# Two attention layers on eight cores: the QKV bias moved into the weights, rotation and high and low parts read from PSUM, and full-height, full-width TensorE operands

## The chip, the cores and the metric

The kernel runs on all 8 cores of one Trainium2 chip. Each core holds one image and computes both layers for it alone; the cores exchange nothing. The metric is the device time of the slowest core in microseconds (us). Lower is better.

## The reference

Eight images of 16 x 16 tokens with 192 channels go through two transformer layers with 12 heads of 16 channels.

```python
# layer 0
qkv = norm(x) @ w_qkv.T + b_qkv;  q, k = rotate(q), rotate(k)      # x1*cos - x2*sin, x2*cos + x1*sin
x = x + gamma_1 * (softmax(q*scale @ k.T) @ v @ w_proj.T + b_proj)  # attention over all 256 tokens
x = x + gamma_2 * (gelu(norm(x) @ w_fc1.T + b_fc1) @ w_fc2.T + b_fc2)
# layer 1: windows of 14 x 14 in an image padded to 28 x 28, relative positions in the scores
attn = q*scale @ k.T + rel_h(q) + rel_w(q)
x = x + (softmax(attn) @ v @ proj_w + proj_b);  x = x + mlp(norm(x))
```

All arithmetic is float32. In the benchmark the QKV biases are zero vectors, but the kernel has to add them.

## The kernel before

A core keeps its 256 tokens in two tiles (t = 0, 1) of 128 partitions. The program is written by hand, engine by engine, with semaphores; each engine works through its own list in the written order, so an instruction that waits holds up everything behind it on that engine.

**The order on TensorE (L1018 to L1098).** For each layer: `transpose_tokens` (L786) turns the normalised tokens, `project_qk` (L798) makes queries and keys in banks 1 and 2, `transpose_stacks` (L812) turns the stacked operands, `scores` (L872) makes the scores whose row maxima DVE takes (`maxima`, L390), `transpose_maxima` (L897) turns the maxima, `scores_T` (L910) makes the transposed scores with the maxima subtracted, which ACT exponentiates (`probabilities`, L576), `weighted_values` (L928) multiplies them by the values, then come the projection (`project`, L972) and the perceptron (`hidden`, `down`, L987 and L1001). Layer 1 has `relative_products` (L828) ahead of its scores and `padding_products` (L857) among them. Between the parts `keep_clock` (L1013) issues matmuls of a tile of ones that nobody reads; the table `WARM` (L55) says how many at each place, for layer 0 and layer 1.

**Stacks.** A query is held as a high and a low part, in a stack of 64 rows for each head (high, low, high, padding), and a key likewise; products of such float32r operands add up to a float32 product. ACT makes the high parts (`high_part`, L528), DVE the low parts (`low_part`, L340). In layer 0 two heads stand in the upper and lower 64 rows of a tile (`QP`, `KP`, L132; `operands`, L866), so a matmul of the scores uses 64 of the 128 rows of the array. In layer 1 rows 64 to 127 hold the relative terms and a matmul uses all 128 rows.

**Queries and keys.** DVE adds the bias and moves the product from PSUM to SBUF (`queries_keys`, L320). In layer 0 the rotation follows: DVE multiplies by the cosines (`rotate`, L329), POOL by the sines (`sine_half`, L650), DVE adds the two (`rotated`, L335).

**Relative products.** For each of 7 blocks of queries (`rel_block`, L240) TensorE multiplies the 64-row query stacks by 64 x 32 tables `RW`: 30 matmuls by image row (L849, mostly of 168 columns) and 86 by image column (L851, 24 or 36 columns each in most cases, 168 in two and 48 in two), 116 in all. ACT and DVE write the high and low part of the result into rows 64 to 127 of `QT`.

**POOL** raises variances to the power -1/2 (`inverse_deviation`, L645), fills the pads of the stacks, issues one DMA, scales weights (L690 to L702), splits `W1` of both layers into high and low parts (`split_fc1`, L678), and splits the relative and padding tables (`split_tables`, L704). This list runs in the order of L752 to L779.

**Loads.** SP issues x, the constants, the ones table and then every weight (L271 to L284); ACT issues the QKV weights and bias of layer 0 (L590 to L592).

Of the kernel before, what the change touches and what calls it, by code (L numbers as in the profile page):

```python
# [17 lines left out]
ALU = mybir.AluOpType  # L18
# [8 lines left out]
WS = 14  # L27
# [27 lines left out]
WARM = {"load": (10, 0), "qkv": (0, 1), "stack": (8, 0), "second": (0, 0), "scores": (0, 6),   # L55
# [16 lines left out]
def build(nc, d, out):  # L72
    ctx = ExitStack()
    with ctx:
# [9 lines left out]
        def sharing(name, shape, dt):  # L84

            with ExitStack() as other:
# [15 lines left out]
        WQ0, WQ1 = each("WQ0", [P, 3 * C]), each("WQ1", [C1, 3 * C])  # L102
        b_qkv = each("b_qkv", [P, 3 * C])
        WP = each("WP", [P, 2, C])
        W1 = each("W1", [P, 2, F])
        WF = each("WF", [P, 4, F], dt=F32R)
# [5 lines left out]
        RW = sb("RW", [ST, 2 * WS, RB], F32R)  # L112
# [11 lines left out]
        xn = each("xn", [P, 2, C], 2 * LAYERS)  # L124
        XG = each("XG", [P, 2, NT], 2 * LAYERS)
        XH = each("XH", [P, 2, NT], dt=F32R)
        XL = each("XL", [P, NT], dt=F32R)
        QK = each("QK", [P, 2, 2 * C])
# [30 lines left out]
        loads = ("x", "consts", "wq0", "wq1", "bq0", "bq1", "wp0", "wp1", "wf0", "wf1", "w20", "w21", "bias0", "bias1",  # L159
                 "ones", "hot", "rw", "pad")  # L160
        in_ = {n: sem(f"in_{n}") for n in loads}
        (warm, cleared, sine_signed, pads_set, layer_scaled, down_scaled, wf_high, wf_split, rw_high, rw_split,
         pad_high, pad_split, ones_set) = (sem(n) for n in ("warm", "cleared", "sine_signed", "pads_set", "layer_scaled",
                                                  "down_scaled", "wf_high", "wf_split", "rw_high", "rw_split",
                                                  "pad_high", "pad_split", "ones_set"))
# [4 lines left out]
        qk_mm, qk_done, v_mm, v_done = sem("qk_mm"), sem("qk_done"), sem("v_mm"), sem("v_done")  # L170
# [63 lines left out]

        def rel_parts(ap):

            return ap[:, :, 0:RB].rearrange("p h (a j) -> p h a j", a=2)[:, :, :, 0:WS]
# [11 lines left out]
        def put_bank(l, keys, b, part, copy):  # L249

            src = bank[STACK_BANKS[keys][b]][:].rearrange("p (m t) -> p m t", m=2)
            if part is None:
                return copy((KP if keys else QP)[:, 2 * b:2 * b + 2, :], src)
# [13 lines left out]
        def _(sp):  # L267
# [4 lines left out]
            load("consts", consts[:], d["consts"])  # L272
            load("ones", ONEf[:], d["one"])
            for l in range(LAYERS):
                if l:
                    load("wq1", WQ0[l][:], d["wqkv1"][0:P])
                    load("wq1", WQ1[l][:], d["wqkv1"][P:C])
                    load("bq1", b_qkv[l][:], d["bqkv1"].broadcast_to([P, 3 * C]))
# [13 lines left out]
        def _(dve):  # L292
# [27 lines left out]
            def queries_keys(l, t):  # L320
                dve.wait_ge(qk_mm, 2 * l + t + 1)
                if l == 0 and t == 0:
                    dve.wait_ge(in_["bq0"], 16)
                elif t == 0:
                    dve.wait_ge(in_["bq1"], 16)
                v.tensor_tensor(QK[l][:, t, :], bank[QK_BANK[t]][:, 0:2 * C], b_qkv[l][:, 0:2 * C], ALU.add)\
                    .then_inc(qk_done, 1)
# [893 lines left out]
```

## Time and profile before

| | |
|---|---|
| median of 2 runs | 135.15 us (134.42 to 135.89) |
| the profiled execution | 134.89 us |
| its span on the slowest core (core 1) | 133.1 us |
| spans of the eight cores | 122.7 to 133.1 us |
| TensorE busy | 121.6 us (91%) |
| DVE, ACT, POOL busy | 62.0, 48.1, 48.1 us |
| granted TensorE clock, mean of core 1 | 0.782 |

The span goes from a core's first to its last instruction; the 1.8 us between 133.1 and 134.89 lie around it. The granted clock is a share of 2.4 GHz: 1.00 is the upper of the two levels and 0.50 is 1.2 GHz. A busy TensorE says little by itself, since at the lower level the same matmul is busy about twice as long.

### The profile page before, as it was taken

The page shows a single profiled execution, that of the slowest core. Times are in us where ns is not written, and L with a number is a line of the kernel's source. Part 1 is how long each engine was busy: PE and PEld are TensorE (multiplying, and loading weights), DVE is VectorE, ACT ScalarE, POOL GpSimd, SP SyncE. Part 2 cuts the span into 40 slices and gives each one's busy share as a digit, 9 for nine tenths or more (in the row PEclk, how much of TensorE's full clock was granted, in tenths as well). Part 3 has the DMA queues.
Part 4 walks back from the last instruction along what each step waited for, and adds up shares of the span by engine and source line. Part 5 has one row for each costly group of instructions (what it writes and reads, how often), then busy time and mean ns, then how long its engine had stood idle before and what let it go on. Part 6 is the DMA issues. An engine that isn't in the chain of part 4 may idle for free.

```text
span 133.1 us, 2028 instructions; the slowest of 8 cores (122.7 to 133.1 us)
## 1 busy us (share of the span) xinstructions
PE 121.6 (91%) x778; PEld 94.4 (71%) x778; DVE 62.0 (47%) x158; ACT 48.1 (36%) x101; POOL 48.1 (36%) x60
## 2 busy tenths in 40 slices
PE   6579977999999999996999899999999999997992
PEld 6422666766765654984999459897979976684991
DVE  5353499955240101367105569653578501568002
ACT  0080144011455341503443259541032776603430
POOL 0094599998999950006002400000022220115000
PEclk9965589755555555699999999955555999999999
DMA  3999999993000000000000000000000000000001
GB/s 76 211 131 139 334 294 272 258 335 134 0 0 0 2 0 5 0 0 0 0 5 0 2 0 0 5 0 0 0 0 5 0 2 0 0 5 0 0 0 59
DMA packets 3625, 7.57 MB, mean 57 GB/s; under 512 B 352, under 2 KB 2016, under 8 KB 3616
## 3 DMA queue, kind: packets, MB, share of 16 engines
q1 hardware_dynamic: 2464, 5.93, 16.5%
q10 hardware_dynamic: 368, 0.74, 3.7%
q0 software_dynamic: 784, 0.79, 2.6%
q8 instruction: 6, 0.10, 0.3%
q14 instruction: 3, 0.02, 0.1%
HBM read 7.25 MB, written 0.20 MB: 56 GB/s over the span
## 4 chain that ended last, share of the span: by engine, by line
PE 76%; DVE 12%; DMA 3%; ACT 2%; issue 2%; POOL 2%; POOLq 0%; DVEq 0%
PE bank L1016 8%; PE bank L924 7%; PE bank L893 7%; PE bank L796 6%; PE bank L795 6%; PE bank L1009 6%; PE bank L998 5%; PE bank L925 5%; PE bank L943 4%; DMA X<-in_x 3%; PE bank L824 3%; PE bank L851 3%; PE bank L849 3%; PE bank L946 2%; POOL rstd L648 2%
## 5 line engine op out<-in xcount | busy, mean ns | idle before, releaser
L1016 PE MATMUL bank<-ones 128*128 128x128 f32 x158 | 28.3, 327 | 1.0 <-DVE ones L457 1.0
L1016 PEld LDWEIGHTS bank<-ones 128*128 128x128 f32 x158 | 24.6, 232 | 4.8 <-issue 3.7
L395 DVE TENSOR_REDUCE smax<-bank 128x2 f32<-128x392 f32 (+1 forms) x24 | 13.8, 620 | 8.7 <-PE bank L893 8.7
L580 ACT ACTIVATE PT<-bank 128x452 f32<-128x452 f32 x24 | 12.5, 548 | 13.8 <-PE bank L925 13.6
L648 POOL TENSOR_TENSOR rstd<-veps,half 128x1 f32<-128x1 f32 x8 | 4.3, 553 | 32.5 <-DVE veps L308 32.5
L925 PE MATMUL bank<-mT,ONE 64*128 64x196 f32 (+3 forms) x48 | 13.8, 349 | 0.0
L925 PEld LDWEIGHTS bank<-mT,ONE 64*128 64x128 f32 (+1 forms) x48 | 10.9, 267 | 0.0
L998 PE MATMUL bank<-XH,WF 128*128 128x256 f32 x48 | 9.7, 304 | 1.3 <-DVE XH L443 1.2
L415 DVE TENSOR_TENSOR den<-bank,pw 128x8 f32<-128x8 f32 x6 | 1.0, 167 | 19.6 <-PE bank L957 19.5
L519 ACT ACTIVATE QT<-bank 64x512 fp32r<-64x512 f32 (+4 forms) x14 | 7.4, 559 | 5.6 <-PE bank L851 3.8
L725 POOL TENSOR_TENSOR D<-PREL,Mx 128x48 f32<-128x48 f32 (+1 forms) x2 | 0.9, 486 | 23.4 <-DVE Mx L368 23.4
L796 PE MATMUL bank<-WQ,XG 64*128 64x384 f32 (+1 forms) x16 | 9.1, 667 | 0.0
L1009 PE MATMUL bank<-W,GT 128*128 128x192 f32 x48 | 9.1, 325 | 0.0
L525 ACT ACTIVATE XG<-bank,consts 128x128 f32<-128x128 f32 (+1 forms) x8 | 3.7, 458 | 14.4 <-PE bank L790 14.4
L924 PE MATMUL bank<-QT 64*128 64x196 f32 (+1 forms) x24 | 8.8, 489 | 0.0
L682 POOL TENSOR_SCALAR WF<-W 128x768 fp32r<-128x768 f32 x4 | 8.6, 2151 | 0.5 <-DMA W<-in_w 0.5
L795 PE MATMUL bank<-WQ,XG 128*128 128x384 f32 (+1 forms) x16 | 8.7, 645 | 0.0
L998 PEld LDWEIGHTS bank<-XH,WF 128*128 128x128 f32 x48 | 7.3, 188 | 2.0 <-issue 1.5
L638 ACT ACTIVATE GT<-bank,consts 128x256 f32<-128x256 f32 x12 | 5.7, 476 | 7.7 <-PE bank L998 7.3
L454 DVE TENSOR_TENSOR Y<-bank,XB 128x192 f32<-128x192 f32 x4 | 1.4, 358 | 14.2 <-PE bank L1009 14.2
L1009 PEld LDWEIGHTS bank<-W,GT 128*128 128x128 f32 x48 | 7.6, 189 | 0.0
L588 ACT ACT_TABLE_LOAD x4 | 5.1, 1283 | 6.7 <-DMA consts<-in_consts 6.7
(118 smaller groups left out, 226.5 us busy)
## 6 DMA issues: line engine op xcount, KB each, us to landing
W<-in_w SPq DMA_DIRECT2D x2, 768.0 KB, 16.2
W<-in_w SPq DMA_DIRECT2D x2, 576.0 KB, 17.7
bias<-in_bias SPq DMA_DIRECT2D x2, 384.0 KB, 14.0
KT<-in_hot POOLq DMA_DIRECT2D x1, 768.0 KB, 18.7
WP<-in_wproj SPq DMA_DIRECT2D x2, 192.0 KB, 13.4
WQ<-in_wqkv ACTq DMA_DIRECT2D x1, 288.0 KB, 5.0
b_qkv<-in_bqkv ACTq DMA_DIRECT2D x1, 288.0 KB, 9.9
WQ<-in_wqkv SPq DMA_DIRECT2D x1, 288.0 KB, 14.5
```

Source lines behind the costliest of these rows:

```text
L395: v.tensor_reduce(smax[t][l][:, i // 2, ODD * (i % 2):ODD * (i % 2) + 2], bank[S_BANKS[u % 3]][:, 0:2 * keys].rearrange("p (h k) -> p h k" ...
L519: return a.activation(dst, src, ACT.Copy)
L580: a.activation(PT[:, h, :], bank[ST_BANKS[h % len(ST_BANKS)]][:, 0:SROW], ACT.Exp).then_inc(p_exp, 1)
L682: last = g_.tensor_scalar(WF[l][:, 2 * r, :], W1[l][:, r, :], 1.0, None, ALU.mult)
L795: mm(o, XG[2 * l][:, 0, tok], WQ0[l][:, cols], start=True, stop=False)
L796: return mm(o, XG[2 * l][0:C1, 1, tok], WQ1[l][:, cols], start=False, stop=True)
L893: last = mm(bank[S_BANKS[u % 3]][:, keys * j:keys * j + keys], q[:, P * t:P * t + P], k[:, 0:keys], start=True, stop=True)
L924: mm(o[:, at:at + queries], k[:, P * c:P * c + P], q[:, 0:queries], start=True, stop=False)
L925: last = mm(o[:, at:at + queries], ONE[rows, j, :], mT[rows, g, 0:queries], start=False, stop=True)
L998: last = mm(o, weights, x, start=n == 0, stop=n == len(steps) - 1)
L1009: last = mm(bank[DOWN_BANK[t]][:, 0:C], GT[:, j, P * t:P * t + P], W2[l][:, j, :], start=j == 0, stop=j == MT - 1)
L1016: mm(bank[k][:, 0:P], ones[:], ones[:], start=True, stop=True)
```

## The change

The diff does six things.

1. The QKV bias becomes a 65th row of the second weight tile, multiplied by a row of ones in the tokens. `b_qkv`, `QK` and the copy of queries and keys to SBUF go. In layer 1 the high and low parts read PSUM; low parts wait for the high part of the keys of the same tile.
2. In layer 0 DVE does the whole rotation: two sine halves and the cosines from PSUM, then the sum. POOL's `sine_half` goes.
3. The constants are loaded first on ACT's queue. SP issues x and waits for its landing before it issues anything else.
4. Layer 0's scores use 128 rows: every head has its own `KP` tile, whose other 64 rows POOL sets to zero at the start, against the tile `QP` of two heads. Filling `KP` takes two copies of 64 rows for each bank where one copy of 128 rows was enough.
5. The relative products use all 128 rows and 128 columns of weights: four consecutive 32-column tables for each matmul, of which the first 32 output rows are used. POOL clears the rows and columns that hold nothing.
6. POOL's list is changed: `W1`'s high part of layer 1 and the high part of `RW` come by two further DMAs that POOL issues; three memsets are added; the low part of the padding table moves to DVE, ahead of layer 0's `normalise(0, 0)`, where it waits for POOL. `WARM` goes from 10 to 14 at "load" and from 0 to 2 at "qkv".

```diff
-WARM = {"load": (10, 0), "qkv": (0, 1), "stack": (8, 0), ...
+WARM = {"load": (14, 0), "qkv": (2, 1), "stack": (8, 0), ...
-        RW = sb("RW", [ST, 2 * WS, RB], F32R)
+        RW = sb("RW", [P, 2 * WS + P // RB - 1, RB], F32R)
+        KP = sb("KP", [P, NH, NT], F32R)
-        QP, KP = QT[:, 0:PAIRS, :], QT[:, PAIRS:NH, :]
+        QP = QT[:, 0:PAIRS, :]
...
+            if l == 0 and keys == 0:
+                return [None] if (b % 2 == 0) == act else []
             if l == 0:
-                return [None] if ((b + keys) % 2 == 0) == act else []
+                return [0] if act else [1]
...
+        def queries_keys(l, t, keys):
+            return heads((bank[QK_BANK[t]] if l else QKR[:, t, :])[:, C * keys:C * keys + C])
...
             load("x", X0[:], d["x"])
-            load("consts", consts[:], d["consts"])
+            sp.wait_ge(in_["x"], 16)
             load("ones", ONEf[:], d["one"])
...
             def rotate(t):
-                dve.wait_ge(qk_done, t + 1)
-                v.tensor_tensor(heads(QKC[:, t, :]), heads(QK[0][:, t, :]),
-                                cos_t[:, t:t + 1, :].broadcast_to([P, 2 * NH, HD]), ALU.mult).then_inc(cos_done, 1)
-            def rotated(t):
+                n = HD // 2
+                dve.wait_ge(qk_mm, t + 1)
+                qk = heads(bank[QK_BANK[t]][:, 0:2 * C])
+                for k in range(2):
+                    v.tensor_tensor(heads(QKS[:, t, :])[:, :, n * k:n * k + n], qk[:, :, n - n * k:HD - n * k],
+                                    sin_t[:, t:t + 1, n * k:n * k + n].broadcast_to([P, 2 * NH, n]), ALU.mult)\
+                        .then_inc(sin_done, 1)
+                v.tensor_tensor(heads(QKC[:, t, :]), qk, cos_t[:, t:t + 1, :].broadcast_to([P, 2 * NH, HD]), ALU.mult)\
+                    .then_inc(cos_done, 1)
+                dve.wait_ge(sin_done, 2 * t + 2)
                 dve.wait_ge(cos_done, t + 1)
-                dve.wait_ge(sin_done, 2 * t + 2)
                 v.tensor_tensor(QKR[:, t, :], QKC[:, t, :], QKS[:, t, :], ALU.add).then_inc(rope_done, 1)
             def low_part(l, t, keys):
-                src = heads((QK[l] if l else QKR)[:, t, C * keys:C * keys + C])
-                dve.wait_ge(high[keys], 2 * l + t + 1)
+                src = queries_keys(l, t, keys)
+                dve.wait_ge(high[1 if l else keys], 2 * l + t + 1)
...
+            def padding_table_low():
+                dve.wait_ge(in_["consts"], 16)
+                dve.wait_ge(in_["pad"], 16)
+                dve.wait_ge(pad_high, 1)
+                v.scalar_tensor_tensor(PAD[2 * HD:3 * HD], PADf[2 * HD:3 * HD], KSCALE,
+                                       PAD[2 * HD:3 * HD].bitcast(F32), ALU.mult, ALU.subtract).then_inc(pad_split, 1)
...
-                queries_keys(l, 0)
                 if l == 0:
                     rotate(0)
-                    queries_keys(l, 1)
-                    rotated(0)
                     rotate(1)
-                else:
-                    low_part(l, 0, 0)
-                    queries_keys(l, 1)
-                if l == 0:
-                    low_part(l, 0, 0)
-                    rotated(1)
+                low_part(l, 0, 0)
                 low_part(l, 0, 1)
...
+                if l == 0:
+                    padding_table_low()
                 normalise(l, 0)
...
+            act.dma_start(consts[:], d["consts"]).then_inc(in_["consts"], 16)
             act.dma_start(WQ0[0][:], d["wqkv0"][0:P]).then_inc(in_["wq0"], 16)
-            act.dma_start(WQ1[0][:], d["wqkv0"][P:C]).then_inc(in_["wq0"], 16)
-            act.dma_start(b_qkv[0][:], d["bqkv0"].broadcast_to([P, 3 * C])).then_inc(in_["bq0"], 16)
+            act.dma_start(WQ1[0][:], d["wqkv0"][P:C + 1]).then_inc(in_["wq0"], 16)
...
             def split_fc1(l):
                 pool.wait_ge(in_[f"wf{l}"], 16)
+                if l == 0:
+                    for r in range(2):
+                        last = g_.tensor_scalar(WH[l][:, r, :], W1[l][:, r, :], 1.0, None, ALU.mult)
+                    last.then_inc(wf_high, 1)
+                    pool.wait_ge(wf_high, 1)
+                else:
+                    pool.wait_ge(in_["wh1"], 16)
                 for r in range(2):
+                    last = g_.tensor_tensor(WL[l][:, r, :], W1[l][:, r, :], WH[l][:, r, :].bitcast(F32), ALU.subtract)
                 last.then_inc(wf_split, 1)
...
+            for odd in range(2):
+                last = g_.memset(KP[ST * odd:ST * odd + ST, 1 - odd:NH:2, :].bitcast(F32), 0.0)
+            last.then_inc(keys_cleared, 1)
+            pool.wait_ge(keys_cleared, 1)
             inverse_deviation(0)
...
+            g_.memset(QT[ST:P, PAIRS:NH, :].bitcast(F32), 0.0).then_inc(rows_cleared, 1)
+            pool.wait_ge(rows_cleared, 1)
+            g_.memset(RW[:].bitcast(F32), 0.0).then_inc(rows_cleared, 1)
+            pool.wait_ge(rows_cleared, 2)
             g_.dma_start(KT[ST:P], d["hot"].unsqueeze(1).broadcast_to([P - ST, NH, NT])).then_inc(in_["hot"], 16)
-            pool.wait_ge(sine_signed, 1)
-            sine_half(0)
-            sine_half(1)
+            g_.dma_start(RW[0:ST, 0:2 * WS], d["rw"]).then_inc(in_["rh"], 16)
+            g_.dma_start(WH[1][:], d["w11"]).then_inc(in_["wh1"], 16)
+            pool.wait_ge(rope_done, 1)
...
+            def table(n):
+                return RW[:, n:n + P // RB, :].rearrange("p n j -> p (n j)")
...
-                    q = QT[0:ST, :, at:at + n].rearrange("p h (r j) -> p r j h", j=width)
+                    q = QT[:, :, at:at + n].rearrange("p h (r j) -> p r j h", j=width)
                     for r in range(n // width):
-                        mm(o[:, r], RW[:, (first + r) % WS, :], q[:, r], start=r == 0, stop=False)
+                        mm(o[:, r], table((first + r) % WS), q[:, r], start=r == 0, stop=False)
                     for c in range(min(width, WS)):
-                        last = mm(o[:, :, c::WS, :], RW[:, WS + c, :], q[:, :, c::WS, :], start=False,
+                        last = mm(o[:, :, c::WS, :], table(WS + c), q[:, :, c::WS, :], start=False,
...
-                    rows = slice(ST * (h % 2), ST * (h % 2) + ST)
-                    return QP[rows, h // 2, :], KP[rows, h // 2, :]
+                    return QP[:, h // 2, :], KP[:, h, :]
...
-                    last = mm(o[:, at:at + queries], ONE[rows, j, :], mT[rows, g, 0:queries], start=False, stop=True)
+                    last = mm(o[:, at:at + queries], ONE[:, j, :], mT[:, g, 0:queries], start=False, stop=True)
```

## Rows read from the trace of the kernel before

**Rows 1.** The page: span, TensorE's granted clock by slices, the chain's shares.
```profile
span 133.1 us, 2028 instructions; the slowest of 8 cores (122.7 to 133.1 us)
...
PEclk9965589755555555699999999955555999999999
...
PE 76%; DVE 12%; DMA 3%; ACT 2%; issue 2%; POOL 2%; POOLq 0%; DVEq 0%
```

**Rows 2.** The cores' list: span and mean granted clock of core 2.
```profile
core 2: 122.7 us, clock 0.889
```

**Rows 3.** Windows of core 1: busy PE, PEld, DVE, ACT, POOL; granted clock; DMA.
```profile
36.00:39.00 3.00, 3.00 (x18) 2.44 (x16) 1.71 (x3) 1.23 (x3) 2.92 (x3) 0.50 0.00 0
...
87.00:90.00 3.00, 3.00 (x46) 2.86 (x45) 1.54 (x4) 1.46 (x3) 0.00 (x0) 0.50 0.00 0
...
105.00:108.00 3.00, 3.00 (x33) 2.78 (x35) 1.12 (x3) 2.64 (x7) 0.97 (x6) 1.00 0.01 3
```

**Rows 4.** Layer 0's attention on core 2, the same columns.
```profile
36.00:39.00 3.00, 3.00 (x31) 1.90 (x30) 0.48 (x3) 1.99 (x6) 2.92 (x3) 1.00 0.00 0
```

**Rows 5.** Timeline (start, length): last stacks' transposes and projection; core 1, then core 2.
```profile
21.39 0.83 PE L824 MATMUL bank<-consts,KS 128*128 128x128 f32 x6
...
57.46 0.91 PE L982 MATMUL bank<-WP,ONT 64*128 64x192 f32 x4
...
22.11 0.83 PE L824 MATMUL bank<-consts,KS 128*128 128x128 f32 x6
...
47.05 0.92 PE L982 MATMUL bank<-WP,ONT 64*128 64x192 f32 x4
```

**Rows 6.** Chain of core 1 (start, length): a QKV product in layer 0 and 1.
```profile
10.27 1.58 PE bank L796 x2
...
75.45 0.84 PE bank L796 x2
```

**Rows 7.** Timeline of core 1: DVE's sum of the rotation, and its copies of stacks.
```profile
15.51 0.55 DVE L338 TENSOR_TENSOR PT<-PT 128x384 f32<-128x384 f32 x1
...
17.51 1.35 DVE L338 TENSOR_TENSOR PT<-PT 128x384 f32<-128x384 f32 x1
...
21.37 1.89 DVE L253 CAST QT<-bank 128x512 fp32r<-128x512 f32 x3
```

**Rows 8.** Chain of core 1 (start, length): relative products and what follows.
```profile
81.12 1.34 PE bank L1016 x12
...
83.11 0.51 PE bank L851 x14
83.62 0.53 PE bank L849 x3
...
90.27 0.94 PE bank L795 x2
...
94.27 2.38 PE bank L863 x12
...
103.05 0.25 PE bank L924
```

**Rows 9.** Timeline: a memset of DVE and POOL's list on core 1; last row core 2.
```profile
1.03 0.38 DVE L460 MEMSET smax<- 128x384 f32 x1
...
17.34 1.11 POOL L694 TENSOR_TENSOR WP<-WP,bias 128x384 f32<-128x384 f32 x1
...
39.97 2.44 POOL L707 TENSOR_SCALAR RW<-RWf 64x896 fp32r<-64x896 f32 x1
...
44.67 1.36 POOL L713 TENSOR_SCALAR PADf<-PADf,consts 128x432 f32<-128x432 f32 x1
...
42.51 0.17 DVE L415 TENSOR_TENSOR den<-bank,pw 128x8 f32<-128x8 f32 x1 [3.33 <-PE bank L957]
```

**Rows 10.** The page: POOL's split of the weights, and the DMA that POOL issues.
```profile
L682 POOL TENSOR_SCALAR WF<-W 128x768 fp32r<-128x768 f32 x4 | 8.6, 2151 | 0.5 <-DMA W<-in_w 0.5
...
KT<-in_hot POOLq DMA_DIRECT2D x1, 768.0 KB, 18.7
```

More of the change, by code:

```diff
@@ L53 @@
 CLASSES = ((1, 1), (0, 1), (1, 0))
-WARM = {"load": (10, 0), "qkv": (0, 1), "stack": (8, 0), "second": (0, 0), "scores": (0, 6),
+WARM = {"load": (14, 0), "qkv": (2, 1), "stack": (8, 0), "second": (0, 0), "scores": (0, 6),
         "rel": (0, 0), "first": (0, 0), "maxima": (2, 1), "rows": (1, 1), "next_maxima": (0, 0), "first_exp": (0, 0),
@@ L101, in build @@
         pad_limit, pad_score, key_scale = (consts[:, AT["pad"].start + k:AT["pad"].start + k + 1] for k in range(3))
-        WQ0, WQ1 = each("WQ0", [P, 3 * C]), each("WQ1", [C1, 3 * C])
-        b_qkv = each("b_qkv", [P, 3 * C])
+        WQ0, WQ1 = each("WQ0", [P, 3 * C]), each("WQ1", [C1 + 1, 3 * C])
         WP = each("WP", [P, 2, C])
-        W1 = each("W1", [P, 2, F])
-        WF = each("WF", [P, 4, F], dt=F32R)
+        W1, WL = [], []
+        for l in range(LAYERS):
+            WL.append(sharing(f"WL{l}", [P, 2, F], F32R))
+            W1.append(sb(f"W1{l}", [P, 2, F]))
+        WH = each("WH", [P, 2, F], dt=F32R)
         W2 = each("W2", [P, MT, C])
@@ L156, in build @@
         PREL = sb("PREL", [P, NH, PW])
-        loads = ("x", "consts", "wq0", "wq1", "bq0", "bq1", "wp0", "wp1", "wf0", "wf1", "w20", "w21", "bias0", "bias1",
-                 "ones", "hot", "rw", "pad")
+        loads = ("x", "consts", "wq0", "wq1", "wp0", "wp1", "wf0", "wf1", "w20", "w21", "bias0", "bias1",
+                 "ones", "hot", "rw", "pad", "rh", "wh1")
         in_ = {n: sem(f"in_{n}") for n in loads}
[L162 to L165, printed above, removed]
+        (warm, cleared, sine_signed, pads_set, layer_scaled, down_scaled, wf_high, wf_split, rw_split,
+         pad_high, pad_split, ones_set, keys_cleared, rows_cleared) = (sem(n) for n in ("warm", "cleared", "sine_signed", "pads_set", "layer_scaled",
+                                                  "down_scaled", "wf_high", "wf_split", "rw_split",
+                                                  "pad_high", "pad_split", "ones_set", "keys_cleared", "rows_cleared"))
         n_stats, n_aggr, n_veps, n_rstd, n_xn, n_xT = (sem(f"norm_{n}") for n in
@@ L252, in put_bank @@
             if part is None:
-                return copy((KP if keys else QP)[:, 2 * b:2 * b + 2, :], src)
+                return copy(QP[:, 2 * b:2 * b + 2, :], src)
+            if l == 0:
+                rows = slice(ST * part, ST * part + ST)
+                return copy(KP[rows, GROUP * b + part:GROUP * b + GROUP:2, :], src[rows])
             return copy((KT if keys else QT)[0:ST, GROUP * b + part:GROUP * b + GROUP:2, :],
@@ L458, in _ @@
             v.memset(half[:], -0.5)
+            for l in range(LAYERS):
+                last = v.memset(XG[2 * l][C1:C1 + 1, 1, :], 1.0)
+            last.then_inc(ones_row, 1)
             for l in range(LAYERS):
@@ L528, in high_part @@
             def high_part(l, t, keys):
-                src = heads((QK[l] if l else QKR)[:, t, C * keys:C * keys + C])
+                src = queries_keys(l, t, keys)
                 if keys == 0:
                     if l:
-                        act.wait_ge(qk_done, 2 * l + t + 1)
+                        act.wait_ge(qk_mm, 2 * l + t + 1)
                     else:
@@ L888, in scores @@
                     elif l == 0:
-                        pe.wait_ge(qk_done, 2)
+                        pe.wait_ge(low[1], 2)
                     keys = NT if t else NM
@@ L920, in scores_T @@
                 q, k = operands(l, h)
-                rows = slice(0, P) if l else slice(ODD * (j % 2), ODD * (j % 2) + ST)
                 o = bank[ST_BANKS[h % len(ST_BANKS)]]
@@ L989, in hidden @@
                     pe.wait_ge(wf_split, l + 1)
-                w = [WF[l][:, r, P * j:P * j + P] for r in range(4)]
+                w = [(WL if r % 2 else WH)[l][:, r // 2, P * j:P * j + P] for r in range(4)]
                 x0, xl, x1 = XH[l][:, 0, :], XL[l][:], XH[l][:, 1, :]
```

64 lines of the change are left out of this document (20 added, 44 removed).

## The prediction

> **What bounds the kernel now.** I read the page first: the chain that ended last spends 76% of its time in TensorE, and the granted clock falls to 5 tenths in three stretches of core 1, the slowest [rows 1]. So TensorE's clock is the thing to follow. The cores' list shows the same program at 122.7 us on core 2, with a mean clock of 0.889 [rows 2] against 0.782 on core 1. The windows say where: in layer 0's attention core 1 has TensorE busy for 3.00 of 3.00 us at clock 0.50, in the relative products again 3.00 of 3.00 at 0.50, but in layer 1's attention 3.00 of 3.00 at 1.00 [rows 3]. In the first window of attention core 2 got 31 matmuls done at 1.00 where core 1 got 18 at 0.50 [rows 3, 4]. The shapes differ: layer 0's attention uses 64 rows of the array (L893, L924), the relative products 64 rows and 32 columns (L849, L851), and layer 1's attention all of both. My reading is that a stretch with part of the array in use doesn't bring the clock back, and one with the whole array does. Core 2 was at 1.00 when it entered layer 0's attention and stayed there. Core 1 had been at 1.00 for nine slices when the relative products, which begin at 82.46, took it down to 0.50 [rows 1, 3, 8].
>
> The Trainium skill (TensorE: Matmul & The Clock Gate, "Why this matters for your kernels") ties the clock to keeping TensorE busy without long idle gaps. By that rule alone the height of operands would not matter; the first two windows of rows 3 are fully busy at 0.50 and speak against its being enough. It is the second rival below.
>
> The sum is made on core 1's span, 133.1 us; the profiled execution took 134.89, so 1.8 us lie around the span. The median of the runs, 135.15, is 0.3 above it.
>
> **The change, part by part.**
>
> *Opening, up to the last transposes of the stacks, now at 21.39 + 0.83 = 22.2 [rows 5].* (a) The four products of the QKV projection take 1.58 us a pair of instructions at the lower clock and 0.84 at the upper [rows 6]. More ones matmuls at "load" and four instructions at "qkv" stand where TensorE was idle and fell to the lower level, so I expect the upper one: 4 x (1.58 - 0.84) = -3.0, plus 4 x 0.11 for the new ones (12 in 1.34 [rows 8]) = -2.5. If the clock is not held it is +0.9. (b) After the second product, at about 15.0, come now 7.2 us of rotation, parts and transposes, of which DVE's sum waits for POOL's sines and takes 1.35 instead of 0.55 [rows 7] beside POOL's work. After the change DVE needs about 2 x 0.3 + 0.56 + 0.55 and gaps = 2.0 a tile, still about 0.4 behind with tile 0, then the low parts 1.5 and the last transposes 0.9: 4.8, so -2.4. If POOL's new work slows DVE as it did in the row of 1.35, the gain is nothing. (c) POOL's memsets of `KP` (two of 1536 elements a partition) stand ahead of the first `rstd`, which is due about 6 us in. No row has a large memset of POOL. Bounds for one: 1536 x 0.38/384 = 1.5 us by DVE's memset [rows 9], 1536 x 2.151/768 = 4.3 by POOL's one-input operation [rows 10], so both end at 3.4 or at 9.0. I take 1.6 each, as a memset reads nothing like the latter: hidden. The upper bound costs 3 us. (d) The constants first, and SP's wait for x: x landed at 5.4 us in any case and the first product waits for the normalised tokens; I take 0, between -0.9 (x without rivals on its queue) and +0.5 (the second weight tile late). Everything that SP queues behind its wait (ones, WP, bias, W1 and so on) is issued some 4 us later; ACT's copy of the ones table is the next to need one, then POOL at 15 us. Opening together: -4.9, between -6.5 and +3.
>
> *Copies of the stacks, +0.6.* ACT makes 5 instead of 3 and DVE 4 instead of 3; one of DVE's is 1.89/3 = 0.63 [rows 7], and DVE's maxima come behind them.
>
> *Layer 0's attention.* From the end of the stacks' transposes to the end of the projection core 1 takes 58.37 - 22.22 = 36.15 us and core 2 47.97 - 22.94 = 25.03 [rows 5]. If 128 rows hold the clock on every core, the slow ones come down to core 2's time: -11.1. The matmuls themselves stay as long, since they stream the same columns: at 1.00 three us hold 33 matmuls of 128 rows in layer 1 and 31 of 64 rows on core 2 [rows 3, 4]. Bounds: -11.1 and 0.
>
> *POOL's list and the new wait, +2.* DVE now waits for POOL's scaling of the padding table before `normalise(0, 0)`, and behind it are all of layer 0's normalisations, on which TensorE's `transpose_outputs(0, 1)` waits. POOL's list from L694 to the end of L713 took 46.03 - 17.34 = 28.7 us; the change takes off 2 x 2.15 of the second split and the 2.44 of L707 [rows 9, 10]: 21.9. It starts at about 15 (pads until 9, memsets 1.6 and 1.0, three DMA issues of about 1), so the table is ready at 37. Core 2's second group is normalised at 42.51 [rows 9], which the opening moves to about 37.5, so the first group must be through by then: just late by 0.5. But the list also waits for the new DMA of W1's high part, 768 KB behind the 768 KB that took 18.7 us [rows 10]: from about 14 us the first lands at 33, the second not much before 35, where POOL wants it at 29.5. That would put the table 5 us later. I take +2, between 0 and +7.
>
> *Layer 1's queries and keys, -0.4.* The copy of 0.56 goes; low parts of the queries now wait for the keys' high part, which gives some back.
>
> *Relative products.* Now 90.27 - 82.46 = 7.8 us for 116 matmuls, about 0.036 each for the short ones (0.51/14) and 0.18 for the long (0.53/3) [rows 8]. With 128 columns of weights a short one can't be faster than its weight load. Nearest rows: the ones matmuls, 128 x 128 with 128 columns, 1.34/12 = 0.11 at the upper clock; the padding products, 128 x 128 with 36 columns, 2.38/12 = 0.20 at the lower [rows 8]. So 100 x 0.11 + 16 x 0.18 = 13.9 at the upper clock: +6.1. At the lower, from about 3.5 us on: 31 done, 85 x 0.20 = 17, together 20.5: +12.7. I take the upper: the whole array is in use. Against it: in a matmul of 36 columns most of the time goes into the load of weights.
>
> The Trainium skill (TensorE: Matmul & The Clock Gate, "LDWEIGHTS") has a rule that speaks against this part: a weight load costs by its columns, not by its rows, about columns / 1.2 in ns. By it a load of 128 columns takes some 107 ns against 27 for 32 columns. The rows of 0.11 and 0.036 agree with the direction, and the sum goes by them.
>
> *After them, if the clock holds.* From 90.27 to the scores at 103.05 [rows 8] are 12.8 us, nearly all at the lower clock. TensorE's part up to the end of the padding products halves, 6.4 to 3.2. Then the padding's maxima (ACT and DVE, 2.6 us) become the path that TensorE's other work hid, then 0.2 of transposes and about 1.9 for scores and copies: 7.9, so -4.9. If the clock doesn't hold, 0.
>
> Sum: -4.9 + 0.6 - 11.1 + 2.0 - 0.4 + 6.1 - 4.9 = -12.6. That gives a span of 120.5. I add 0.7 because the slowest of eight cores counts and some core may still fall for a while in a pause, and 1.8 around it: **123.0 us**. Its own range is 116 to 129.
>
> **Rivals.**
>
> *The clock falls in the relative products all the same.* For it: short matmuls behind long weight loads, and core 1 fell there [rows 3, 8]. Against it: it is the only stretch of 32 columns, and the padding products say nothing, as they ran when the clock was already low. Instead of +6.1 - 4.9 it costs +12.7: 134.5 us, 130 to 138.
>
> *The clock doesn't go by how much of the array is used.* Then layer 0's attention stays as it is and the relative products pay for 128 columns at the lower clock: against my sum +11.1 + 11.5 = 145.6, slower than before. The place is the relative products, the price 12.7 against 4.9 in the opening and at most 0.4 in layer 1; it decides as soon as layer 0's attention gains less than 8. For it: core 2 stayed at 1.00 with 64 rows [rows 4]. Against it: core 1 sat fully busy at 0.50 through most of that stretch, and in layer 1's attention it came back to 1.00 [rows 1, 3]. This is what the rule of the Trainium skill named above would make of the change, and the fully busy windows at 0.50 contradict it.
>
> *POOL's table becomes the path.* DVE stands still before `normalise(0, 0)`, TensorE at `transpose_outputs(0, 1)`, and the idle time may drop the clock: +7 for the wait instead of +2 and some 1 to 3 of clock: 129 to 131.
>
> That the change doesn't do what it says: if `WARM`'s additions don't hold the clock in the opening, +3.4, 126.4, inside the first case's range.
>
> **How the numbers follow.** 0.50 for my case (123), 0.10 for POOL's table (130), 0.24 for the fall in the relative products (134.5), 0.16 for the second rival and what else ends slower (145). The range 116 to 137 takes in the first three but the tail of the third, and leaves out about 0.19. A measurement of this kernel can tell about 2%: faster means below 132.4, slower above 137.9. Faster: 0.50 + 0.09 + 0.07 = 0.66; same: 0.01 + 0.14 = 0.15; slower 0.03 + 0.16 = 0.19.
>
> **What the profile after would show.** The clock at 1.00 in layer 0's attention on all cores (right), or 0.50 (second rival). The relative products at 0.11 a short matmul and clock 1.00, or at 0.20 and 0.50. The last transposes of the stacks near 17 us. `rstd` of the first norm right after its variance, not after a memset. DVE idle before `normalise(0, 0)` with POOL as the releaser, and by how much. The forecast is wrong if the clock stays low in either place, or if POOL's list holds DVE for more than some 4 us.

## The result, and the profile after

The changed kernel takes **140.94 us** (median of 11 runs, 139.99 to 142.38); the kernel before took 134.78 beside it (10 runs, 133.35 to 136.97). The ratio is 1.044, with a 95% interval of 1.039 to 1.050: slower. The forecast was 123.0 us in a range of 116 to 137, with 0.66 for faster. It was wrong in sign, and the time lies outside the range. In some executions of any kernel a group of cores shows a lower granted clock than the rest and the time is longer; medians here are over all executions, ratios leave those out.

The profiled execution took 140.18 us. Its page, with span, granted clock by slices, and the shares of the chain that ended last:

```profile
span 138.4 us, 2057 instructions; the slowest of 8 cores (134.4 to 138.4 us)
...
PEclk9999999999755579999999965555555899999999
...
PE 56%; DMA 25%; DVE 7%; POOL 6%; issue 3%; SPq 1%; POOLq 0%; ACT 0%; DVEq 0%
DMA WH<-in_w 17%; PE bank L863 11%; PE bank L1021 6%; DMA bias<-in_bias 6%; PE bank L1010 5%; PE bank L861 5%; PE bank L1028 5%; PE bank L906 4%; PE bank L994 2%; PE bank L936 2%; DMA X<-in_x 2%; PE bank L831 2%; PE bank L937 2%; PE bank L8
```

Against [rows 1] two things are new. A DMA is the largest single piece of the chain, and it is one that the change added: the high part of layer 1's `W1`. And the low clock of layer 0's attention has shrunk to a dip at a third of the span, while the one that begins in the relative products, as before, has grown from 17 us to 27.

The windows of core 4, the slowest, with busy time of each engine (instructions), granted clock and DMA:

```profile
core 4: us, PE busy (x) PEld busy (x) DVE busy (x) ACT busy (x) POOL busy (x), PEclk, DMA share, GB/s
16.00:33.00 17.00, 15.25 (x135) 13.12 (x133) 10.41 (x18) 9.87 (x23) 10.82 (x6) 1.00 1.06 253
33.00:45.00 12.00, 0.47 (x4) 0.29 (x3) 1.26 (x4) 0.55 (x1) 6.99 (x4) 0.64 0.04 15
45.00:50.00 5.00, 5.00 (x30) 3.53 (x30) 1.81 (x7) 1.87 (x3) 0.00 (x0) 0.50 0.00 0
...
75.00:80.00 5.00, 5.00 (x43) 4.98 (x42) 2.96 (x5) 2.26 (x4) 0.00 (x0) 1.00 0.02 3
...
82.00:97.00 15.00, 15.00 (x72) 15.00 (x71) 2.35 (x4) 2.06 (x4) 0.00 (x0) 0.50 0.00 0
97.00:108.00 11.00, 11.00 (x46) 10.43 (x46) 7.17 (x19) 2.26 (x5) 1.21 (x4) 0.50 0.01 1
```

The first row is what was hoped for: layer 0's attention at 1.00 (on cores 1 and 3 the clock fell for 3.4 us near its start and came back). Then TensorE is busy for 0.47 of 12 us and the clock falls. In the relative products the weight loads fill the time (PEld 15.00 of 15.00), 43 matmuls pass in five us at 1.00 and 72 in fifteen at 0.50.

The chain of core 4 (start, length, work) through both places:

```profile
12.27 23.51 DMA WH<-in_w
...
37.70 1.80 POOL WL L691
39.58 2.07 POOL RW L713
...
41.75 1.38 POOL PAD L717
...
43.25 0.06 DVE PAD L461
...
44.32 0.30 DVE ON L425
...
44.76 0.66 PE bank L969 x2
...
51.76 0.53 PE bank L994 x2
...
75.79 0.63 PE bank L861 x3
76.42 1.47 PE bank L863 x14
...
83.94 2.86 PE bank L863 x14
...
97.03 0.83 PE bank L801 x2
```

The relative products go from 75.79 to 97.03; fourteen short ones took 1.47 us at first and 2.86 later. POOL issues the DMA at 12.27, and it lands 23.5 us later. POOL then still has the low part, `RW` and `PAD` to do before DVE may make `PAD`'s low part and, behind it, `normalise(0, 0)`. POOL's timeline (start, length, the idle time before it and its releaser), DVE's waits (total us, times, longest) and TensorE's group of the page (busy and mean ns, then the idle time before) say who waits:

```profile
35.94 3.56 POOL L691 TENSOR_TENSOR WL<-W,WH 128x768 fp32r<-128x768 f32 x2 [9.04 <-DMA WH<-in_w]
```

```profile
DVE PAD L461 <- POOL PAD L717: 16.3, 1, 16.3
```

```profile
L969 PE MATMUL bank<-consts,OT 128*128 128x128 f32 x12 | 3.0, 343 | 11.5 <-DVE ON L425 11.5
```

The last transpose of layer 0's stacks ends at 16.3, and the last matmul of its projection (timeline of core 4) at 52.6:

```profile
51.69 0.91 PE L994 MATMUL bank<-WP,ONT 64*128 64x192 f32 x4
```

By stages, core 1 of before against core 4 of after, the slowest core of each:

| stage | before, us | after, us | difference | forecast |
|---|---|---|---|---|
| to the last transposes of the stacks | 22.2 | 16.3 | -5.9 | -4.9 (+0.6 for copies) |
| to the end of layer 0's projection | 36.15 | 36.3 | +0.1 | -9.1 |
| to the relative products | 24.1 | 23.2 | -0.9 | -0.4 |
| relative products | 7.8 | 21.2 | +13.4 | +6.1 |
| the rest | 42.8 | 41.4 | -1.5 | -4.9 |

The sum is +5.3 on the spans, 133.1 to 138.4. The first row depends on the core: on the eight cores the stacks' transposes end at 18.2 to 23.0 before and at 16.3 to 18.6 after, and core 4 is the earliest.

### The profile page after: what moved, and what is told of

Its sections match the earlier page's. It is cut to its first block, busy times and chain, and to the rows that moved or that the text cites. A ratio compares the mean times of both kernels' runs of the same rounds, so it can differ in the third digit from the quotient of the medians.

```text
span 138.4 us, 2057 instructions; the slowest of 8 cores (134.4 to 138.4 us)
## 1 busy us (share of the span) xinstructions
PE 117.3 (85%) x790; PEld 103.8 (75%) x790; DVE 60.4 (44%) x162; ACT 49.1 (35%) x103; POOL 41.8 (30%) x57
## 4 chain that ended last, share of the span: by engine, by line
PE 56%; DMA 25%; DVE 7%; POOL 6%; issue 3%; SPq 1%; POOLq 0%; ACT 0%; DVEq 0%
DMA WH<-in_w 17%; PE bank L863 11%; PE bank L1021 6%; DMA bias<-in_bias 6%; PE bank L1010 5%; PE bank L861 5%; PE bank L1028 5%; PE bank L906 4%; PE bank L994 2%; PE bank L936 2%; DMA X<-in_x 2%; PE bank L831 2%; PE bank L937 2%; PE bank L801 2%; PE bank L955 2%
## 5 line engine op out<-in xcount | busy, mean ns | idle before, releaser
L863 PEld LDWEIGHTS bank<-QT,RW 128*128 128x128 f32 x86 | 16.2, 283 | 0.0
L863 PE MATMUL bank<-QT,RW 128*128 128x36 f32 (+3 forms) x86 | 15.9, 330 | 0.0
L969 PE MATMUL bank<-consts,OT 128*128 128x128 f32 x12 | 3.0, 343 | 11.5 <-DVE ON L425 11.5
L937 PE MATMUL bank<-mT,ONE 128*128 128x196 f32 (+1 forms) x48 | 12.3, 278 | 0.0
L367 DVE TENSOR_TENSOR QT<-bank,QT 32x504 fp32r<-32x504 f32 (+2 forms) x7 | 4.3, 607 | 16.5 <-ACT QT L531 16.5
L691 POOL TENSOR_TENSOR WL<-W,WH 128x768 fp32r<-128x768 f32 x4 | 7.2, 1819 | 9.1 <-DMA WH<-in_w 9.0
L937 PEld LDWEIGHTS bank<-mT,ONE 128*128 128x128 f32 x48 | 9.2, 191 | 0.0
L1010 PE MATMUL bank<-XH,WH 128*128 128x256 f32 x24 | 7.7, 328 | 1.3 <-DVE XH L449 1.2
L531 ACT ACTIVATE OT<-bank 128x256 f32<-128x256 f32 x6 | 2.3, 385 | 16.0 <-PE bank L958 16.0
L861 PE MATMUL bank<-QT,RW 128*128 128x168 f32 (+2 forms) x30 | 7.8, 389 | 0.0
L461 DVE SCALAR_TENSOR_TENSOR PAD<-PADf,PAD 16x432 fp32r<-16x432 f32 x1 | 0.6, 597 | 16.3 <-POOL PAD L717 16.3
## 6 DMA issues: line engine op xcount, KB each, us to landing
W<-in_w SPq DMA_DIRECT2D x2, 768.0 KB, 16.3
WH<-in_w POOLq DMA_DIRECT2D x1, 768.0 KB, 23.5
```

Of the source, the lines that this page charges most:

```text
L531: return a.activation(dst, src, ACT.Copy)
L691: last = g_.tensor_tensor(WL[l][:, r, :], W1[l][:, r, :], WH[l][:, r, :].bitcast(F32), ALU.subtract)
L861: mm(o[:, r], table((first + r) % WS), q[:, r], start=r == 0, stop=False)
L863: last = mm(o[:, :, c::WS, :], table(WS + c), q[:, :, c::WS, :], start=False, stop=c == min(width, WS) - 1)
L937: last = mm(o[:, at:at + queries], ONE[:, j, :], mT[:, g, 0:queries], start=False, stop=True)
L1010: last = mm(o, weights, x, start=n == 0, stop=n == len(steps) - 1)
```

## The experiments

Kernel 1 is the kernel of experiment 1, and so on.

**1. Without the wait for POOL's table.** The low part of the padding table goes back behind layer 0's attention.

```diff
                 result(l)
+                if l == 0:
+                    padding_table_low()
...
-                if l == 0:
-                    padding_table_low()
                 normalise(l, 0)
```

> The changed kernel with one thing moved: DVE makes the low part of the padding table after layer 0's result instead of ahead of layer 0's first normalisation. My theory: that wait (for POOL's scaled table, which waits for the second DMA of W1) holds TensorE idle for 11 us in layer 0's attention. Then the stretch from the last transposes of the stacks to the end of the projection falls from 36.0 to about 25.5 us, the clock stays at 1.00 in it, and the time from 140.9 to about 130.5 us. Rival: POOL's list is the path anyway and catches the next waiter, the first rstd of layer 0's perceptron, so that less than 4 us come back.

Measured: 133.46 us beside 135.25, ratio 0.989 (0.976 to 1.001). Two windows of core 6, the slowest, inside layer 0's attention:

```profile
18.00:33.00 15.00, 11.71 (x95) 10.09 (x94) 12.42 (x18) 7.33 (x19) 10.03 (x5) 1.00 1.16 264
33.00:42.00 9.00, 8.58 (x87) 6.84 (x85) 2.94 (x11) 5.09 (x10) 7.04 (x4) 1.00 0.04 12
```

From the end of the stacks' transposes to the end of the projection are 18.1 to 42.9 = 24.8 us on this core, the 25.0 of the forecast; on the eight cores the stage took 22.3 to 24.8 us where it took 30.3 to 36.3 in the changed kernel. POOL's `PAD` is still ready only at 41.8; nobody waits for it. The total gained 7.5 us, less than the stage, and came 3 us above the 130.5 expected. On this core the opening was 1.8 us longer than on core 4 of the changed kernel, and in the relative products, 22.8 us, the clock fell 3 us after their start instead of 5 and stayed low for 34 us instead of 27.

**2. Relative products of 64 rows x 32 columns again**, with the wait left in.

```diff
-                    o = bank[k][:, 0:NH * n].rearrange(...)
-                    q = QT[:, :, at:at + n].rearrange(...)
+                    o = bank[k][0:RB, 0:NH * n].rearrange(...)
+                    q = QT[0:ST, :, at:at + n].rearrange(...)
...
-                return RW[:, n:n + P // RB, :].rearrange("p n j -> p (n j)")
+                return RW[0:ST, n, :]
```

> The changed kernel with the relative products as they were: 64 rows, 32 columns of weights. My theory: loads of 128 columns bound the short matmuls at 0.107 us (clock 1.00) and 0.213 (0.50), so the stretch falls from 21.2 to about 7.8 us and the time from 140.9 to about 128 us; the clock falls in it and stays at 0.50 until the scores behind it, as in the kernel before. Rival: the wide form at least buys a higher clock for what follows, then the stretch behind the relative products gets longer by 3 us or more and the gain is 10 or less.

Measured: 127.34 us, ratio 0.937 (0.925 to 0.950), 13.6 us below the changed kernel. That is the +13.4 of the table.

**3. Both repairs.**

> Both edits: the padding table's low part after layer 0's result, and the relative products at 64 rows and 32 columns. My theory: the two costs lie one after the other and add up: 140.9 - 10.5 - 13 = about 117.5 us, some 13% faster than the kernel before. Rival (one of the two only hides the other, or POOL becomes the path): above 122 us.

Measured: **118.90 us** (118.19 to 120.01), ratio 0.880 (0.870 to 0.890). All cores end within 114.6 to 116.4 us. The two causes add up: 7.5 + 13.6 = 21.1 against 140.94 - 118.90 = 22.0. The rest of the change is worth 12% of the kernel before.

**4. Layer 0 on 64 rows again**, from kernel 3.

```diff
-                    return QP[:, h // 2, :], KP[:, h, :]
+                    rows = slice(ST * (h % 2), ST * (h % 2) + ST)
+                    return QP[rows, h // 2, :], KP[rows, h, :]
...
+                rows = slice(0, P) if l else slice(ODD * (j % 2), ODD * (j % 2) + ST)
...
-                    last = mm(..., ONE[:, j, :], mT[:, g, 0:queries], ...)
+                    last = mm(..., ONE[rows, j, :], mT[rows, g, 0:queries], ...)
```

> The kernel with both edits, but layer 0's scores use 64 rows again (the separate key tiles and all else stay). My theory: 128 rows hold the clock there; with 64 rows most cores fall to 0.50 in layer 0's attention, up to 11 us longer, and the slowest of eight falls in nearly every run: 118.9 becomes 125 to 130 us. Rival: the clock is held by the opening's matmuls alone, and rows don't matter; then the time stays within 2 us of 118.9 and the clock at 1.00.

Measured: 129.22 us beside 134.89 for before. A window of core 1 in layer 0's attention:

```profile
24.00:36.00 12.00, 11.82 (x56) 9.02 (x55) 4.14 (x9) 5.05 (x13) 5.14 (x3) 0.50 0.80 179
```

TensorE is busy for 11.82 of 12 us and stays at 0.50; every core was at 0.50 for 17 to 31 us there, and in kernel 3 none was between 19.5 and 47 us. Everything else is equal, so the height of the operands is worth 10 us. In layer 0 the other 64 rows of each head's `KP` tile hold only zeros: the added rows need not carry work.

**5. Relative products of 64 rows x 128 columns**, from kernel 3: which of the two sizes makes them long?

```diff
-                return RW[0:ST, n, :]
+                return RW[0:ST, n:n + P // RB, :].rearrange("p n j -> p (n j)")
```

> The kernel with both edits, but the relative products with 64 rows and 128 columns of weights (half of the widening). My theory: the columns of the weights set the length of a short product and the rows nothing, so the stretch takes 20 to 23 us as in the full widening and the time is about 132 to 134 us, with the clock at 0.50 from some 3 to 5 us into it. Rival: rows cost too, then it is clearly shorter than 20 us.

Measured: 133.99 us, one run. The products take 21.9 to 23.2 us, as with 128 rows in the changed kernel (20.9 to 22.0 on its cores, 21.2 on core 4), and the clock falls 2.5 to 4.2 us after their start on all cores. The columns of the weights set the length.

**6. Relative products of 128 rows x 32 columns**, from kernel 3: the height alone.

```diff
-                    q = QT[0:ST, :, at:at + n].rearrange(...)
+                    q = QT[:, :, at:at + n].rearrange(...)
...
-                return RW[0:ST, n, :]
+                return RW[:, n, :]
```

> From the kernel with both repairs (118.9 us beside 135.2 before, ratio 0.880), the relative products with 128 rows and still 32 columns of weights. Theory R (height of the operands alone holds the clock): it stays at 1.00 through the relative products, and the 13.7 us at 0.50 that follow their start there go; the products stay at 7.6 to 7.8 us or less, the stretch from their end to the scores gets shorter, and the time is 114 to 116 us, ratio about 0.855. Theory L (matmuls of 24 to 36 columns leave most of the array's time to weight loads, so the clock falls whatever the height, as it did with 128 x 128 operands in the changed kernel): it falls again 4 to 5 us in, 118.5 to 119.5 us, ratio 0.88.

Measured: **116.82 us** (116.25 to 117.81) beside 134.2, ratio 0.871 (0.862 to 0.881). The interval overlaps that of kernel 3, which ran on another occasion, so the times alone don't part them. The windows do; first core 0 of kernel 3 in the relative products (67.2 to 75.1), then core 0 of this one from the products (65.7 to 72.4) on:

```profile
67.00:71.00 4.00, 4.00 (x60) 3.31 (x59) 3.14 (x5) 2.74 (x6) 0.00 (x0) 0.99 0.02 4
71.00:75.00 4.00, 4.00 (x63) 3.85 (x61) 2.35 (x4) 1.61 (x4) 0.00 (x0) 0.50 0.00 0
```

```profile
66.00:69.00 3.00, 3.00 (x53) 2.62 (x51) 2.44 (x4) 1.92 (x5) 0.00 (x0) 1.00 0.02 5
69.00:72.00 3.00, 3.00 (x57) 2.62 (x56) 2.11 (x4) 1.99 (x4) 0.00 (x0) 1.00 0.00 0
...
77.00:83.00 6.00, 5.74 (x26) 5.40 (x24) 5.65 (x17) 1.30 (x4) 1.65 (x6) 0.50 0.01 3
```

On all eight cores the clock holds through the products, and they take 6.7 to 6.8 us where kernel 3's took 7.4 to 7.9. It falls behind them, on one core at their very end and on six 4 to 9 us later, for 3.4 to 10.3 us; core 5 kept 1.00. Theory R is right for the products and took too much for granted after them: 116.8 lies between the two theories.

**7. Matmuls of ones among the relative products**, from kernel 3: three behind each of the seven blocks, 42 instructions of 128 x 128 in all.

```diff
                     last.then_inc(rel_mm, 1)
                     if b == 0:
                         wait_put(pe, 1, 1, 1)
+                    for _ in range(3):
+                        mm(bank[PREL_BANK][:, 0:P], ones[:], ones[:], start=True, stop=True)
```

> The kernel with both edits, plus three ones matmuls (six instructions, 0.65 us at the upper clock) behind each of the seven blocks of relative products, which stay at 64 rows and 32 columns. My theory: the clock falls there because so little of the array works over the stretch; with full 128 x 128 products among them it stays at 1.00 through the relative products and the first scores of layer 1 on all or nearly all cores. That costs 7 x 0.65 = 4.6 us and gives back 1.3 in the blocks themselves and about 5 behind them: 117 to 118.9 us, and a clock of 1.00 from the start of layer 0's attention to the end. Rival: the clock falls for another reason (the strided operands, the short products themselves); then it falls as before and the time is 123 us or more.

Measured: 128.65 us beside 134.89, 10 us slower than kernel 3; the expectation missed. In the profiled execution two cores kept 1.00 through the products, which took 12.7 us on core 4, 5.1 more than in kernel 3 and about the fillers' price (42 x 0.11 = 4.6); core 4 ended at 118.1. On the other six the clock fell all the same and stayed down for 17 to 27 us, where kernel 3 had 13.7 on most cores. A window of core 7:

```profile
71.00:74.00 3.00, 3.00 (x24) 2.64 (x23) 0.71 (x2) 0.58 (x1) 0.00 (x0) 0.50 0.00 0
```

Fillers that do not hold the clock are paid at the lower level and prolong the stretch. In the other three executions three or four of the eight cores had a mean clock of 0.97 or more; why some hold and others don't is open.

**8. Matmuls of ones behind the relative products**, from kernel 6.

```diff
-        "rel": (0, 0), "first": (0, 0), "maxima": (2, 1), ...
+        "rel": (0, 3), "first": (0, 3), "maxima": (2, 3), ...
```

> The kernel with both repairs and relative products of 128 rows x 32 columns (116.8 us, ratio 0.871), with 3 fillers of ones more behind layer 1's relative products, behind its first scores, and 2 more behind the 36-column padding products: 8 of two instructions each, 16 x 0.11 = 1.8 us, of which some 0.9 us fills idle time of TensorE. In that kernel the clock held through the relative products on all cores and fell only 4 to 11 us after their end, for 3.4 to 10.3 us. Theory F (more full-size matmuls there keep it): the last stretch at 0.50 goes on most cores, 114 to 116 us. Theory G (as with the fillers among the relative products, which made that kernel 10 us slower, they cost their own time and do not stop the fall): 117.5 to 120 us.

Measured: 114.72, 115.73, 120.56, 120.90 and 121.15 us. In the last three, two neighbouring cores had a mean clock of 0.87 to 0.90 and ended at 116.6 to 119.4, the other six at 111.7 to 115.1. A window of core 7 in the execution of 114.72, from behind the products on:

```profile
73.00:80.00 7.00, 6.17 (x52) 5.93 (x51) 5.01 (x14) 1.36 (x3) 0.93 (x2) 1.00 0.01 2
```

Seven of the eight cores stayed at 1.00 behind the relative products, and the eighth fell for 3.4 us: theory F. Two runs of that kind are too few for a ratio, and the median of all five, 120.56, is worse than kernel 6's. None of kernel 6's five executions had such a pair of cores; whether the fillers have a part in it is open. The version to keep from this study is kernel 6.

**9. POOL splits `W1` itself again**, from the changed kernel, with no DMA for the high part.

```diff
-                if l == 0:
-                    for r in range(2):
-                        last = g_.tensor_scalar(WH[l][:, r, :], W1[l][:, r, :], 1.0, None, ALU.mult)
+                for r in range(2):
+                    last = g_.tensor_scalar(WH[l][:, r, :], W1[l][:, r, :], 1.0, None, ALU.mult)
...
-                else:
-                    pool.wait_ge(in_["wh1"], 16)
...
-            g_.dma_start(WH[1][:], d["w11"]).then_inc(in_["wh1"], 16)
```

> The changed kernel, but POOL makes the high part of layer 1's W1 itself again (4.3 us of its time) and issues no DMA for it. My theory: what made POOL's table late is the landing of that DMA at 35.8 us and not POOL's own work, so POOL begins the second split when W1 itself is there, near 30 us, the padding table is ready 1 to 5 us sooner in spite of 4.3 us more work, and the time is 136 to 140 us. Rival: POOL's work is what is late, then the time grows by up to 4 us.

Measured: 142.27 us, one run, where 136 to 140 were expected. POOL's waits (us in total, times, longest):

```profile
POOL WH L684 <- DMA W<-in_w: 4.0, 2, 3.6
```

The table was ready at 43.4 instead of 43.1. Without the DMA POOL waits 3.6 us for the load of `W1` itself and then works 4.3 us more. The load that POOL waits for is late in either form, so the new DMA gained and lost next to nothing; the mistake is the wait for something that late.

**10. TensorE kept busy during the wait**, from the changed kernel.

```diff
                 scores_T(l, 11)
+                for _ in range(0 if l else 96):
+                    mm(bank[S_BANKS[2]][:, 0:P], ones[:], ones[:], start=True, stop=True)
                 transpose_outputs(l, 1)
```

> The changed kernel (140.9 us), with 96 matmuls of the tile of ones ahead of layer 0's second transposition of outputs, where TensorE stood idle for 11.5 us. Nobody reads them. It parts the wait from the clock. If the wait for the padding table costs only its own time, the end of layer 0's projection stays at 52.3 us and the total at 139.5 to 141.5. If the idle time also cost clock (it was at 0.50 from 36.4 to 50.0, of which 5.2 us lie behind the wait), it stays at 1.00, and the projection ends 2.5 us earlier or so and the total comes to 137 to 139. The relative products fall to 0.50 and take 21 us in both cases.

Measured: 154.58 us. The size was wrong: each of the 96 is two instructions, and the fillers took 21.4 us at the upper clock, 10 longer than the wait. As a total it says nothing, but its trace parts wait and clock. On core 7 the stretch from the transposition behind the fillers (57.65) to the end of the projection (62.27 + 0.92) is 5.5 us at 1.00; in the changed kernel it was 44.76 to 52.60 = 7.8 on core 4. So the idle time cost 2.3 us of clock beside its 11.5. The relative products of core 7 (86.2 to 107.7):

```profile
86.00:91.00 5.00, 5.00 (x42) 4.98 (x41) 2.54 (x4) 2.24 (x5) 0.00 (x0) 1.00 0.01 3
91.00:107.00 16.00, 16.00 (x78) 16.00 (x77) 3.02 (x5) 2.26 (x5) 0.00 (x0) 0.51 0.00 1
```

This core had been at 1.00 from 5.8 us on, and the clock fell 5 us into the products as before. The earlier idle time is not what made it fall.

**11. Fewer matmuls of ones in the opening**, from kernel 3: `WARM` at "load" 10, at "qkv" 0, as before the change.

> The kernel with both edits, but the ones matmuls as before the change (10 at load, none at qkv). My theory: the longer run of ones carries the upper clock into the QKV products of layer 0, worth 2.5 to 3 us in them; without it the products take 1.58 us a pair instead of 0.66 and the time becomes 121 to 123 us. Rival: the earlier landing of x and the constants alone shortens the pause enough; then the time stays within 1 us of 118.9.

Measured: 118.96 us against kernel 3's 118.90. Two of eight cores took 5.3 us for the QKV products where the others took 2.7, the length at the lower clock, and were 2 us later behind them; they ended at 115.4 to 115.5 us, the others at 114.3 to 115.4. The additions to `WARM` are not needed.

**12. The first loads in their old order**, from kernel 3.

```diff
             load("x", X0[:], d["x"])
-            sp.wait_ge(in_["x"], 16)
+            load("consts", consts[:], d["consts"])
...
-            act.dma_start(consts[:], d["consts"]).then_inc(in_["consts"], 16)
```

> From the kernel with both repairs, the order of the first loads put back as it was before the change: the constants on SP's queue behind x, and SP issues everything at once without waiting for x. In the changed kernel x landed 2.9 us after its issue instead of 4.65. The prediction counted the constants and the wait at 0, between -0.9 and +0.5. Theory A: x lands about 1.7 us later and the whole kernel with it, since the start waits for nothing else: 120 to 121 us. Theory B: the slack behind the QKV projection (a run with fewer matmuls of ones had this part 2 us slower on two cores and ended level) takes it up: within 0.7 us of 118.9.

Measured: 120.34 us, ratio 0.894 (0.885 to 0.904). x took 3.3 to 5.8 us from its issue on the eight cores, where it took 2.8 to 4.1 in kernel 3. Three cores fell to 0.50 at about 8 to 11 us and needed 3.2, 4.4 and 5.3 us for the QKV products instead of 2.7. The 1.4 us go the way of theory A; the intervals overlap, so the size is loose.

## Why the prediction was wrong

*What bounds the kernel.* Right: TensorE's clock, and in layer 0 the height of the operands. Kernels 3 and 4 differ in nothing else and by 10 us. The second rival, that the height doesn't matter, is refuted there. The Trainium skill (TensorE: Matmul & The Clock Gate, "Why this matters for your kernels") asks for a TensorE kept busy; the trace agrees where it went idle for 11.5 us and lost its clock, and contradicts it as a sufficient rule: 11.82 of 12 us busy at 0.50 with 64 rows.

*Opening, -4.9: it became -5.9.* The end of the stacks' transposes was forecast near 17 and came at 16.3 on core 4 and by 18.6 on the last of the eight. The QKV pair came down from 1.58 [rows 6] to 0.65 us where I had 0.84. POOL's memset took 1.39 us where I had 1.6, and was hidden. The ground was partly wrong: I credited the clock to `WARM` and counted the loads at 0. Kernel 11 shows that `WARM`'s additions add nothing to the time, kernel 12 shows x's earlier landing as worth some 1.4 us.

*Layer 0's attention, -11.1.* Right by kernel 1: 24.8 us on its slowest core. In the changed kernel the next step hid it.

*POOL's list and the new wait, +2: this step failed.* It cost 11.5 us of idle time and 2.3 of clock on core 4, and 7.5 us of the whole kernel. The mechanism was right and its price was not. The second DMA was put at "not much before 35" and landed at 35.8. Behind it POOL had the low part (3.6 us), `RW` (2.1) and `PAD` (1.4), so the table came at 43.1, where the prediction's own figures give 37 + 5 = 42; I then charged only part of that. The larger error is the time at which the table is wanted. It was taken from core 2's second group, 37.5, whereas TensorE already had nothing to do from 33.2. So the bound, +7, and with it the third rival's price of 8 to 10, was too low for the stage.

*Relative products, +6.1 and then -4.9: these steps failed.* The price of a short matmul at the upper clock was right (0.11 from [rows 8], measured 1.47 / 14 = 0.105), and so was that at the lower (0.20; 2.86 / 14 = 0.204). What failed is "I take the upper: the whole array is in use". The clock fell 5 us in, and 13.4 against 12.7 is the first rival's number. With the clock low the -4.9 behind them went too: the last row of the table has -1.5. Even core 5 of kernel 6, which kept 1.00 there, took 39.2 us from the end of the products to its end against 42.8 before, so the -4.9 was too large by about 1 us in any case. I had named the evidence against my choice, "in a matmul of 36 columns most of the time goes into the load of weights", and gave it half the chance of the main case. Kernels 5 and 6 separate the two sizes: with 128 columns of weights the products take three times as long and the clock falls; with 128 rows and 32 columns it holds. Why the wide loads lose the clock although all 128 rows and columns are loaded is not shown; at 128 rows the runs tie the fall to the width of the loads. The Trainium skill's rule (same page, "LDWEIGHTS") that a load costs by columns and not by rows holds here: 64 x 128 took as long as 128 x 128, and 128 x 32 no longer than 64 x 32.

*The chances.* The main case needed two doubtful steps to go well, the clock in the relative products and POOL's table. I gave the two failures 0.24 and 0.10 as if they excluded each other and had no case in which both come. They did. The 134.5 for the first alone already holds 2.0 for the table; with the 7.5 of kernel 1 in its place it is 140.0, outside the range and 1 us from the measured 140.94. The two have separate causes, so the chance of both was the product of the two, and it needed a place in the sum.

## What to carry to other kernels

Widen a matmul in the direction that costs nothing: rows of the stationary and moving operands, even zero rows, held TensorE's clock here where the weights' columns stayed as they were, while columns of weights are paid in each load and decide the time where the moving operand is short. Before a wait is put ahead of work on the path, follow the list of the engine that is waited for to its last input, a late DMA included, and compare it with the time at which the consumer's consumer runs dry. When a change has several doubtful steps with separate causes, the case in which two fail needs its own number.

## What the runs showed of the hardware

- 64 of 128 rows, busy 11.82 of 12 us: granted clock 0.50. The same work with 128 rows, zeros in half of one operand: 1.00 on all cores from 19.5 to 47 us (kernels 3 and 4).
- Full-size operands alone do not hold it: short products of 24 to 36 columns behind 128-column loads fell from 1.00 to 0.50 within 2.5 to 6 us on all cores of all five kernels that had them, TensorE busy throughout (5.00 of 5.00 us before the fall). One of the five, kernel 5, had 64 rows.
- 42 filler instructions among the products of 64 rows held two cores of eight through them; 16 behind products of 128 rows held seven of eight (one profiled execution each).
- A DMA of 768 KB that POOL issued at 12.27 us landed 23.5 us later, with the other loads in flight (253 GB/s on the core from 16 to 33 us).
- POOL clears 64 x 1536 float32 elements in 1.37 to 1.39 us.
